# Tokens loaded as fp32 by SyncE and cast by ScalarE, seven single query units, attention's transfers issued from ScalarE's queue

**Trace summary.** The page is one execution under the profiler, slowest core; times in us unless marked ns, Lnnn a source line. Parts: engine busy times, 40 slices in busy tenths (PEclk is TensorE's granted clock), DMA queues, the critical chain, the costliest instruction groups (busy, mean ns, idle before and its releaser), DMA issues.

```text
span 2733.8 us, 39473 instructions; the slowest of 8 cores (2700.3 to 2733.8 us)
## 1 busy us (share of the span) xinstructions
PE 2565.9 (94%) x12196; PEld 1162.3 (43%) x12196; DVE 1487.8 (54%) x2296; ACT 1245.5 (46%) x1856; POOL 393.5 (14%) x472
## 2 busy tenths in 40 slices
PE   4779999999999999999999999999899999979998
PEld 1324444444444444444444444444344444434443
DVE  4843333333456656666777776777564643345333
ACT  4336566656466666645555555545344211101111
POOL 1000111111111111111111121221011111101111
PEclk8878999999999999999999999999999999989999
DMA  9479899999467767757888887787689655585552
GB/s 181 114 235 317 285 312 310 312 317 319 154 218 224 241 216 244 225 158 207 222 222 222 229 221 210 209 215 208 207 291 299 224 157 151 156 275 164 152 154 95
DMA packets 277052, 606.45 MB, mean 222 GB/s; under 512 B 145904, under 2 KB 183920, under 8 KB 236656
## 3 DMA queue, kind: packets, MB, share of 16 engines
q1 hardware_dynamic: 217648, 476.76, 57.2%
q0 software_dynamic: 59200, 127.16, 17.4%
HBM read 510.28 MB, written 101.97 MB: 224 GB/s over the span
## 4 chain that ended last, share of the span: by engine, by line
PE 75%; DMA 10%; DVE 7%; issue 5%; ACT 3%; SPq 0%; DVEq 0%; POOL 0%; ACTq 0%; POOLq 0%
PE bank L733 71%; DMA d_w3p<-lb 2%; DMA wf<-wo 1%; DMA xs<-x 1%; DMA rb<-d_h 1%; DMA wf<-wq 1%; DVE lb L861 1%; PE bank L767 1%; DVE eb L982 1%; DMA wf<-wv 1%; DMA wf<-w 1%; PE bank L783 1%; PE bank L763 1%; ACT eb L1141 0%; PE bank L793 0%
## 5 line engine op out<-in xcount | busy, mean ns | idle before, releaser
L733 PE MATMUL bank<-xr,lb 128*128 128x512 f16 x7616 | 1729.2, 387 | 73.9 <-ACT sn L1098 45.0
L733 PEld LDWEIGHTS bank<-xr,lb 128*128 128x128 bf16 x7616 | 744.9, 99 | 973.2 <-issue 200.8
L733 PE MATMUL bank<-rb,l 128*128 128x512 f16 x2464 | 536.3, 381 | 15.7 <-DMA rb<-d_h 15.7
L733 PEld LDWEIGHTS bank<-rb,l 128*128 128x128 fp8e4 x2464 | 241.8, 98 | 310.0 <-issue 22.1
L901 DVE TENSOR_TENSOR sn<-sn,bank 128x512 f32<-128x512 f32 x168 | 115.2, 686 | 371.8 <-PE bank L733 361.8
L1088 ACT COPY sn<-bank 128x512 f32<-128x512 f32 x168 | 98.5, 587 | 472.5 <-PE bank L733 472.0
L1093 ACT COPY sn<-bank 128x512 f32<-128x512 f32 x168 | 98.3, 585 | 268.2 <-PE bank L733 267.9
L872 DVE TENSOR_TENSOR lb<-lb 128x1024 bf16<-128x1024 bf16 x113 | 89.8, 794 | 227.1 <-ACT lb L1075 220.1
L733 PE MATMUL bank<-ao,lb 128*128 128x512 bf16 x896 | 198.1, 382 | 11.1 <-ACT sn L1098 6.1
L1075 ACT CAST lb<-wf 128x2048 bf16<-128x2048 f32 x90 | 171.2, 1902 | 57.3 <-DMA wf<-wq 22.0
L1080 ACT ACTIVATE lbi<-wf,sml 128x2048 int16<-128x2048 f32 x88 | 177.2, 2013 | 0.0
(11 more groups left out here) (92 smaller groups left out, 2012.8 us busy)
## 6 DMA issues: line engine op xcount, KB each, us to landing
wf<-w SPq DMA_DIRECT2D x152, 1024.0 KB, 6.8
ab<-w SPq DMA_DIRECT2D x88, 1024.0 KB, 14.0
l<-d_w3p SPq DMA_DIRECT2D x112, 352.0 KB, 3.7
wf<-wo SPq DMA_DIRECT2D x32, 1024.0 KB, 7.8
wf<-wq SPq DMA_DIRECT2D x26, 1024.0 KB, 10.0
wf<-w SPq DMA_DIRECT2D x32, 768.0 KB, 7.1
d_h<-thb POOLq DMA_DIRECT2D x44, 512.0 KB, 5.0
wf<-wk SPq DMA_DIRECT2D x16, 1024.0 KB, 16.3
```

Of the source, the lines that this page charges most:

```text
L733: m_ = e.matmul(out=bank[PBANK[pos]][:], lhsT=lt, rhs=rt, start=(q == 0 and pos not in (2, 5)), stop=end, skip_group_check=True)
```

**Starting point.**

| | before |
|---|---|
| runs, us | 2820.51, 3131.05, 2753.01 (median 2820.51) |
| profiled execution: time, us | 2735.37 |
| its span on the slowest core, us | 2733.8 |
| TensorE busy | 2565.9 us, 94% |
| VectorE busy | 1487.8 us, 54% |
| ScalarE busy | 1245.5 us, 46% |
| GpSimd busy | 393.5 us, 14% |
| mean granted TensorE clock, slowest core | 0.967 |
| HBM read and written | 612 MB, mean 224 GB/s |

**Reference program.**

```python
def quantize(w):                       # EPS = 1e-8
    gamma = jnp.mean(jnp.abs(w))
    return jnp.clip(jnp.round(w / (gamma + EPS)), -1.0, 1.0)

def attn(x):                           # x: (2, 8192, 2048), 16 heads of 128
    q = (x @ Wq.T).reshape(B, S, 16, 128)   # k and v alike
    scores = jnp.einsum('bshd,bsgd->bshg', q, k) / math.sqrt(128)
    p = jax.nn.softmax(scores, axis=-1)
    return jnp.einsum('bshg,bsgd->bshd', p, v).reshape(B, S, 2048) @ Wo.T

def ffn(x):                            # w1, w2: (5632, 2048); w3: (2048, 5632)
    hidden = sigmoid(x @ quantize(w1).T) * (x @ quantize(w2).T)
    return hidden @ quantize(w3).T

xn = layernorm(x)                      # over the last axis, eps = 1e-5
out = x + attn(xn) * silu(ffn(xn))
```

**Patch.** Tokens: the 16 loads were issued by GpSimd, with a conversion from fp32 to bf16 in the transfer, straight into `xs`. They are now issued by SyncE as fp32 into three new buffers `xf`, with the first five loads of weights between them, and ScalarE casts each into `xs`. The squares of block 0 move from ScalarE to VectorE, and the four weight sums of the first unit move ahead of `stat(1)`. Seven query units instead of five run single. The first `ab` loads wait for the last norm (`s_nd` 64) and no longer for the last token sum (`s_ts` 32). The slots of the casts, the sums and the attention's steps shift. Attention's loads `ql`, `kl`, `vl`, `aol` and its store `aost` are issued by ScalarE, with the same waits.

```diff
-N0SINGLE = 5
+N0SINGLE = 7
@@ fill
-            a = (1, 2) if single else (1, 3)
+            a = (0, 3) if single else (1, 4)
             act[z + a[0]].append(("cast", pi, 0))
             act[z + a[1]].append(("cast", pi, 1))
             if dstep:
-                b = (2, 3, 4, 5) if single else (3, 5, 7, 9)
+                b = (4, 4, 5, 6) if single else (5, 6, 7, 9)
...
-                b = (4, 4, 6, 7, 9)
+                b = (5, 5, 7, 8, 10)
...
             w += [(z + a[0] - 6, ("p", pi, 0)), (z + a[1] - 6, ("p", pi, 1))]
...
-            sp.append((at - 12, ("ab", k)))
+            sp.append((max(at - 12, 25), ("ab", k)))
...
-            at = z0 + 5 + (k // 3) * 14 + (0, 3, 6)[k % 3]
+            at = z0 + 7 + (k // 3) * 14 + (0, 3, 5)[k % 3]
             act[at].append(("a3", k))
...
             dve[a + 3].append(("nm", i))
-            pe[a + 5].append(("T", i))
-            dve[a + 6].append(("tv", i))
-            pe[a + 8].append(("AV", i))
-            act[a + 9].append(("ao", i))
+            pe[a + 6].append(("T", i))
+            dve[a + 7].append(("tv", i))
+            pe[a + 9].append(("AV", i))
+            act[a + 10].append(("ao", i))
             if i % 4 == 3:
                 b = i // 4
                 if b < 15:
-                    sp.append((a + 1, ("ql", b + 1)))
-                    sp.append((a + 6, ("vl", b + 1)))
+                    act[a + 2].append(("ql", b + 1))
+                    act[a + 8].append(("vl", b + 1))
                 if b < 14:
-                    sp.append((a + 17, ("kl", b + 2)))
-                sp.append((a + 13, ("aost", b)))
+                    act[a + 18].append(("kl", b + 2))
+                act[a + 14].append(("aost", b))
...
-        act[5] += [("sq", 3, i) for i in range(4)]
-        act[6] += [("sq", 3, i) for i in range(4, 8)]
+        act[2] += [("xc", 12), ("xc", 13)]
+        act[3].append(("xc", 14))
+        act[5].append(("xc", 15))
+        act[6] += [("sq", 3, i) for i in range(4)]
+        act[7] += [("sq", 3, i) for i in range(4, 8)]
@@ sync_program
+        def load_x(g):
+            if g >= 3:
+                e.wait_ge(s_xc, g - 2)
+            k, q = g // 4, g % 4
+            t0 = BLKS[k] * 512
+            e.dma_start(out=xf[g % 3][:], in_=d_x[4 * q:4 * q + 4, :, t0:t0 + 512].rearrange(
+                "k p t -> p k t")).then_inc(s_xf[g % 3], 16)
+
+        for g in range(16):
+            load_x(g)
+            if g in (3, 7):
+                load_w(g // 4 * 2)
+                load_w(g // 4 * 2 + 1)
+            elif g == 14:
+                load_w(4)
...
             elif task[0] == "ab":
                 k = task[1]
                 if k >= NAB:
                     e.wait_ge(s_abd, k - NAB + 1)
                 else:
-                    e.wait_ge(s_ts, 32)
+                    e.wait_ge(s_nd, 64)
@@ gpsimd_program: load_x and its four calls are gone
@@ tensor_program, stats
-            e.wait_ge(s_xl[xb][i // 2], 16 * (use + 1))
+            e.wait_ge(s_xc, 4 * k + i // 2 + 1)
@@ vector_program
         e.memset(epsb[:], EPS_LN).then_inc(s_eps, 1)
+        for i in range(8):
+            e.wait_ge(s_xc, i // 2 + 1)
+            if i >= 2:
+                e.wait_ge(s_stp, i - 1)
+            x = xs[0][:, 2 * i:2 * i + 2, :]
+            e.tensor_tensor(out=sq[i % 2][:], in0=x, in1=x, op=Alu.mult).then_inc(s_sq, 1)
         stat(0)
         norm_block(0)
+        for k in range(4):
+            left_sum(0, k)
         stat(1)
         norm_block(1)
-        for k in range(4):
-            left_sum(0, k)
@@ scalar_program
+        def xcast(g):
+            k, q = g // 4, g % 4
+            b, use = xsb(k)
+            e.wait_ge(s_xf[g % 3], 16 * (g // 3 + 1))
+            if use and q == 0:
+                e.wait_ge(s_stp, 8)
+                e.wait_ge(s_nd, 16)
+            e.copy(out=xs[b][:, 4 * q:4 * q + 4, :], in_=xf[g % 3][:]).then_inc(s_xc, 1)
...
-        for i in range(8):
-            square(0, i)
+        for g in range(4):
+            xcast(g)
+        cast(0, 0)
         root(0)
-        cast(0, 0)
         cast(0, 1)
-        for i in range(8):
-            square(1, i)
-        root(1)
-        for i in range(8):
-            square(2, i)
+        for k in (1, 2):
+            for q in range(4):
+                xcast(4 * k + q)
+                square(k, 2 * q)
+                square(k, 2 * q + 1)
+            if k == 1:
+                root(1)
```

More of the change, by code:

```diff
@@ L141, in fill @@
             if pc is not None:
-                pool[z + 10].append(("w3st", pi))
+                pool[z + 11].append(("w3st", pi))
         self.nab = 88
@@ L157, in fill @@
         for k in range(48):
-            at = z0 + 5 + (k // 3) * 14 + (0, 3, 6)[k % 3]
+            at = z0 + 7 + (k // 3) * 14 + (0, 3, 5)[k % 3]
             act[at].append(("a3", k))
             w.append((at - 3, ("a", k)))
-        self.gam3_at = z0 + 16 * 14 + 3
+        self.gam3_at = z0 + 16 * 14 + 5
         A0 = 7 * self.gv0 + 12
@@ L176, in fill @@
                 if b < 15:
-                    sp.append((a + 1, ("ql", b + 1)))
-                    sp.append((a + 6, ("vl", b + 1)))
+                    act[a + 2].append(("ql", b + 1))
+                    act[a + 8].append(("vl", b + 1))
                 if b < 14:
-                    sp.append((a + 17, ("kl", b + 2)))
-                sp.append((a + 13, ("aost", b)))
+                    act[a + 18].append(("kl", b + 2))
+                act[a + 14].append(("aost", b))
         for b in range(-1, 15):
             a = A0 + SET_SLOTS * (4 * b + 3)
-            for q, (k0, v0) in enumerate(((25, 26), (28, 29), (31, 38), (37, 46))):
+            for q, (k0, v0) in enumerate(((25, 26), (28, 30), (31, 39), (37, 47))):
                 if b + 2 < 16:
@@ L187, in fill @@
                 pool[a + v0].append(("pa", b + 1, q))
-        self.att_end = A0 + SET_SLOTS * 63 + 15
+        self.att_end = A0 + SET_SLOTS * 63 + 17
         g = 7 * self.gv0
-        sp += [(g + 1, ("kl", 0)), (g + 1.1, ("ql", 0)), (g + 1.2, ("vl", 0)), (g + 20, ("kl", 1))]
+        act[g + 2] += [("kl", 0), ("ql", 0), ("vl", 0)]
+        act[g + 20].append(("kl", 1))
         pool[g + 5] += [("pk", 0, q) for q in range(4)]
         i3 = (self.gam3_at - A0) // SET_SLOTS
-        at = A0 + SET_SLOTS * i3 + 9
+        at = A0 + SET_SLOTS * i3 + 10
         self.gam3_set = i3 + 1
@@ L237, in fill @@
         for r in (2, 3, 0, 1):
-            sp.append((self.att_end, ("aol", 0, r)))
+            act[self.att_end].append(("aol", 0, r))
         for i, (k, h) in enumerate(TORD):
@@ L241, in fill @@
         for i, r in enumerate((2, 3, 0, 1)):
-            sp.append((o0 + 3 + 2 * i, ("aol", 1, r)))
+            act[o0 + 3 + 2 * i].append(("aol", 1, r))
         for i, (k, h) in enumerate(TORD):
@@ L324, in build_program @@
     xs.append(atk("xs2", 96, [128, 16, 512], BF16))
+    xf = [atk(f"xf{i}", 72 + 8 * i, [128, 4, 512], F32) for i in range(3)]
     sq = [atk(f"sq{i}", 144 + 2 * i, [128, 2, 512], BF16) for i in range(2)]
@@ L377, in build_program @@
     s_const = sem("const")
-    s_xl = [[sem(f"xl{i}_{q}") for q in range(4)] for i in range(3)]
+    s_xf = [sem(f"xf{i}") for i in range(3)]
+    s_xc = sem("xc")
     s_sq, s_stp = sem("sq"), sem("stp")
@@ L475, in wait_w_free, with load_w @@
                 e.wait_ge(s_cast, 2 * x[1] + x[2] + 1)
+        def load_w(i):
+            x = pl.wstream[i]
+            wait_w_free(i)
+            if x[0] == "a":
+                j, (c0, cw) = pl.a3[x[1]]
+                e.dma_start(out=wf[i % 2][:].rearrange("p a b -> p (a b)")[:, 0:cw],
+                            in_=d_w3[j, :, c0:c0 + cw]).then_inc(s_w[i % 2], 16)
+                return
+            pi, half = x[1], x[2]
+            ui, pc = preps[pi]
+            if ui is None:
+                j, c = pc
+                wd = width(pi)
+                src = d_w3[j + 8 * half].rearrange("p (a k) -> p a k", a=2)[:, :, c * 1024:c * 1024 + wd]
+                e.dma_start(out=wf[i % 2][:, :, 0:wd], in_=src).then_inc(s_w[i % 2], 16)
+            else:
+                kind, j, _ss = units[ui]
+                step = 22 if kind in "gu" else 8
+                e.dma_start(out=wf[i % 2][:], in_=d_w[kind][j + step * half].rearrange(
+                    "p (a k) -> p a k", a=2)).then_inc(s_w[i % 2], 16)
@@ L477, in sync_program @@
         for _, task in pl.sp:
             if task[0] == "w":
[L479 to L500, removed]
+                if task[1] > 4:
+                    load_w(task[1])
@@ L569, in gpsimd_program @@
     def gpsimd_program(e):
[L570 to L585, removed]
         for m in range(pl.nslot + 2):
@@ L662, in stats @@
             b = st_banks(k)
-            xb, use = xsb(k)
+            xb = xsb(k)[0]
             if i == 0 and k >= 2:
                 e.wait_ge(s_vs, 3 if k == 2 else 15)
-            e.wait_ge(s_xl[xb][i // 2], 16 * (use + 1))
+            e.wait_ge(s_xc, 4 * k + i // 2 + 1)
```

(41 more changed lines are left out.)

**Predicted.** With TensorE busy for 94% of the span, only its idle time and slow clock could be won back. 7 + 17 + 10 + 12 - 6 = 40 us, from 2735 to 2695; predicted 2700 us, between 2662 and 2760.

**Outcome.** New time over old: 1.023, so slower.

The changed kernel is slower: it took 2800 to 2837 us, the kernel before 2746 and 2753 us. The ratio after to before is 1.023, with a 95% interval of 1.013 to 1.033, so the loss is clear of the noise, and whether it is more than 2% stays open. A few executions are slower throughout, whatever the kernel (2821 and 3131 us before; 3027 us changed, with the granted clock of four cores at 0.87 instead of 0.97), and all times and ratios here leave them out.

The account below looks back on a forecast made before the run.

Parts of the forecast that it names:

- The start: Before the first products: weight sums ahead of the second statistics save 3 us, tokens by the faster queue some 4; together 7 us.
- The query stage: Query units: TensorE's stalls at the first gamma load, 17 us, and its slow clock after them, 10 us.
- 17 of stalls: Query stage: the new wait is met earlier and two more single units give the norm time; wins 17 us.
- 10 of clock: Query stage after the stall: 214 matmuls at 273 ns against 216 at full clock, 12 us; 10 us counted back.
- a term of 6 us: Cost against the gains: two megabytes more weights with casts, and ScalarE holding snapshots while issuing attention's transfers; 6 us.
- Attention: Attention steps: transposes one slot later cut TensorE's 22.9 us wait for the softmax weights; priced at 12 us.
- Attention's transfers on ScalarE: Attention's loads and store: ScalarE holds snapshots back while waiting to issue them; part of the 6 us cost.
- the way to slower: Attention's 72 issues: ScalarE waits for GpSimd's copies, holding TensorE 1.2 us each, 86 us; near 2780 us; slower by over 2%: 0.07.

**Why the prediction was wrong.**

The forecast was 2700 us, 40 us won; the kernel took 2800 to 2837 us and was 2.3% slower. Positions are given below as slots of the plan: a slot is one product of 8 matmuls, seven make a unit for one half of the tokens, the query stage's single units end by slot 98, and the gate units begin at slot 336.

**The main cause was not in the sum at all.** The forecast counted the shifted slots as a gain for attention alone, and put what they do to the order of the loads of weights at nothing. While the first gate units run, ScalarE also reads w3 once for its mean absolute value (the gamma pass), three pieces to every 14 slots, through the same two buffers as the units' weights. The change moved the third piece from slot 11 to slot 12. The list of loads is sorted by slot, and this piece now tied with the next unit's weights and fell behind them, though it is used three slots ahead of them. With two buffers in rotation, the piece could be loaded only two slots before ScalarE read it, and such a load takes some 6 us where a slot takes 1.7. ScalarE, working in order, stood at that load with the copies of PSUM that TensorE waits for (the snapshots) behind it. Its waits for these buffers in the 231 slots of the gamma pass were 121 us, against 49 before, and these slots took 497 us instead of 455. With only the order mended, they took 449 us and the changed kernel 2742 to 2745 us, level with the kernel before on the same chip (2732 to 2740 us). With only the order spoiled, the kernel before became 2.7% slower.

**The start, 7 us expected, 2 to 3 us for a moment and nothing kept.** The step said that VectorE's second statistics hold up the first product at 72.11 us, that tokens by a faster queue bring these statistics forward by 4 us, and that four weight sums moved ahead of them save 3 us. That product was not the first: 16 matmuls of the first unit ran at 49.2 us already. The statistics did not come sooner. Their reciprocal, at 53.07 us before, is this in the changed kernel:

```profile
53.38 3.35 DVE L785 RECIPROCAL st<-st 128x512 f32<-128x512 f32 x1 [0.92 <-ACT st L1046]
```

ScalarE must now cast each megabyte of tokens (1.9 us) and square it (2.0 us), and this chain of 3.9 us a piece ran without a gap from 33.5 to 49.3 us. The first block's reciprocal even came 4 us later than before (30.95 against 26.91 us). The weight sums moved ahead saved their 3 us on VectorE, and the slots behind the first two began 2 to 3 us sooner; by slot 28 this was gone (145.1 against 144.9 us).

**The query stage, 27 us expected (17 of stalls, 10 of clock), little kept.** Of TensorE's 168 us without work, 29 fell between 72 and 330 us, so most of the idle time did not lie there as the forecast had it, though the longest stall did. That stall was read rightly: without the 14.5 us wait, slot 35 began 16 us sooner. The granted clock rose too. Windows of the kernel before, then of the changed one (us, busy time of each engine, clock, DMA share, GB/s):

```profile
137.00:205.00 68.00, 50.23 (x177) 19.81 (x175) 28.86 (x46) 23.65 (x24) 5.50 (x8) 0.70 0.77 236
205.00:260.00 55.00, 54.10 (x207) 22.23 (x206) 23.08 (x35) 33.49 (x34) 4.13 (x7) 0.81 0.99 313
```

```profile
137.00:205.00 68.00, 57.04 (x253) 24.74 (x254) 34.98 (x56) 34.08 (x34) 7.03 (x10) 0.97 0.97 295
205.00:260.00 55.00, 45.97 (x195) 19.16 (x194) 20.13 (x32) 33.61 (x33) 4.20 (x6) 0.94 0.99 309
```

But from 205 us on TensorE did fewer matmuls at the higher clock (195 against 207), as the DMA engines were full and it waited for weights. The term that was mis-sized is the two further single units. The forecast said that they were needed to give the norm its time, and priced them as two megabytes within a term of 6 us. They read 4 MB more, which at 312 GB/s is 13 us, and they were not needed: with five single units the second half of the tokens was ready in time, the 98th slot began at 288 us (302 us with seven in the changed kernel, 304 us before), and the first gate unit at 707 us against 719 us before. So the gain from the stall lasts if no bytes are added. The gain from the clock was not seen in either kernel. The Trainium skill, page "DMA: Bandwidth & Descriptors", section "Specifications", gives about 358 GB/s as the limit of HBM per core; here, with eight cores loading together, the changed kernel's full slices stayed at 300 to 318 GB/s, and the measured figure is the one to plan by.

**Attention, 12 us expected, at most half of it seen in time.** The step said that transposes one slot later save TensorE's wait for the softmax weights. That wait fell from 22.9 to 1.4 us, but the wait for the transposed weights behind it grew from 2.5 to 14.6 us. With the load order mended, the slots of the gamma pass took 6 us less than in the kernel before. No run had this shift alone, so its worth is not shown apart from the rest.

**Attention's transfers on ScalarE, a small part of 6 us in the sum, 86 us in the way to slower.** The forecast's way to slower was that 72 issues from ScalarE each hold up TensorE by 1.2 us. The mechanism showed, with a size between: with the transfers back on SyncE, slots 567 to 1064 took 989 us against 1003 to 1006 us in three kernels that issue them from ScalarE, so 14 to 17 us; the kernel before took 983 us. The Trainium skill, page "Trainium Kernel Development and Optimization", section "Key Constraints", says that transfers issued from SyncE, ScalarE or GpSimd share the same 16 DMA engines, so that a further issuing engine saves issue time alone. That agrees: a load of 1 MB of weights took 6.7 us from issue to landing against 6.8 us before, while ScalarE's issues held up work that TensorE waits for (three in a row at the first attention loads kept ScalarE 6.9 us and TensorE 5.0 us). Which of the 72 transfers cost most was not taken apart.

That the forecast named a slower outcome near 2780 us, with a chance of 0.07, is no credit to it: that outcome rested on these transfers, and the loss came mainly from the load order.

So of the parts of the loss, the load order is shown in both directions (48 us in its slots, about 60 us in the ratios of the timed runs), and the transfers by one run and its trace. Some 6 us behind slot 567 stay open; there ScalarE also waited longer for GpSimd's stores of w3 (77 against 51 us in all), which no run put back. No run combined the mended order with five single units and the transfers on SyncE, so what the rest of the change is worth was not measured.

**What to carry to other kernels.**

In a rotation of buffers, the order of the loads must be the order of the uses. After any shift of slots, list for each load how many slots lie between the last use of its buffer and its own use, and compare with the time of one load; a tie in a sort key can turn 4 to 7 slots into 2 and 3, and no engine's busy time shows it. Where a stage runs at the DMA limit, count the bytes that a change adds there: the 4 MB here took back 9 to 14 us of the 16 us that an earlier start had won. Before a transfer goes onto the queue of a compute engine that others wait for, price how long it can hold that engine.

**What was not expected of the hardware.**

In the query stage, a higher granted clock brought no more matmuls: from 190 us on, the kernel with five single units made 372 in 100 us at a granted clock of 0.81, and the changed kernel 382 in 110 us at 0.97. The DMA engines were at 0.97 or more in both. TensorE was busy for 98 of the 100 us in the first and for 87 of the 110 us in the second, so at the slower clock TensorE just kept pace with the loads, and at the faster one it waited for them. The windows of the one with five single units, and then of the changed kernel:

```profile
190.00:290.00 100.00, 97.65 (x372) 40.00 (x371) 36.58 (x57) 57.13 (x60) 9.84 (x14) 0.81 0.97 313
```

```profile
190.00:300.00 110.00, 87.36 (x382) 36.56 (x379) 39.08 (x62) 64.87 (x64) 9.82 (x14) 0.97 0.99 315
```
